# The last of 23 chunks leaves the sorted expert path, and two normalizations share one GpSimd power

**Profile.** The page is one execution under the profiler, slowest core; times in us unless marked ns, Lnnn a source line. Parts: engine busy times, 40 slices in busy tenths (PEclk is TensorE's granted clock), DMA queues, the critical chain, the costliest instruction groups (busy, mean ns, idle before and its releaser), DMA issues. The chain is left out here.

```text
span 755.0 us, 12584 instructions
## 1 busy us (share of the span) xinstructions
PE 539.1 (71%) x3196; PEld 484.7 (64%) x3196; DVE 461.1 (61%) x1935; ACT 234.6 (31%) x644; POOL 451.9 (60%) x485
## 2 busy tenths in 40 slices
PE   2694567673887887679996898779996975989200
PEld 2683456672777686568885887668886864978100
DVE  4676787567465666846875556846645671676322
ACT  2511322202344333333443342324332331434000
POOL 6512376615477773446776666436777775777674
PEclk9797557665698876779997787879989897999655
DMA  7298100110866642196785665178887875999221
GB/s 146 50 305 237 33 26 24 35 29 26 297 206 205 189 145 71 42 312 196 238 260 154 202 203 167 49 241 284 277 264 235 256 233 187 374 343 322 91 80 63
DMA packets 91613, 133.97 MB, mean 177 GB/s; under 512 B 15538, under 2 KB 62890, under 8 KB 91542
## 3 DMA queue, kind: packets, MB, share of 16 engines
q1 hardware_dynamic: 79542, 110.41, 47.2%
q0 software_dynamic: 11520, 22.35, 9.4%
q10 hardware_dynamic: 480, 0.41, 0.4%
HBM read 97.02 MB, written 39.76 MB: 181 GB/s over the span
## 5 line engine op out<-in xcount | busy, mean ns | idle before, releaser
L1107 POOL DMA_INDIRECT xbuf<-x,pos x180 | 184.9, 1027 | 108.7 <-DVE pos L1429 52.8
L671 PE MATMUL gu<-space 128*128 128x256 f32 (+1 forms) x1032 | 233.9, 368 | 10.5 <-DVE space L1610 10.5
L1121 POOL DMA_INDIRECT gat<-ybuf,ypos x180 | 178.7, 993 | 63.4 <-issue 54.5
L1610 DVE SCALAR_TENSOR_TENSOR space<-gu,space 128x256 f32<-128x256 f32 (+1 forms) x258 | 106.6, 418 | 167.3 <-ACT space L999 95.6
L999 ACT ACTIVATE space<-gu,space 128x256 f32<-128x256 f32 (+1 forms) x258 | 109.6, 426 | 284.0 <-PE gu L671 280.0
L671 PEld LDWEIGHTS gu<-space 128*128 128x128 f32 x1032 | 178.0, 215 | 28.5 <-DVE space L1610 12.7
L671 PE MATMUL dn<-space 128*128 128x128 f32 x796 | 127.1, 303 | 23.4 <-DVE space L1610 23.2
L671 PEld LDWEIGHTS dn<-space 128*128 128x128 f32 x796 | 118.6, 216 | 33.8 <-DVE space L1610 29.5
L1055 POOL TENSOR_TENSOR rs<-ve,nhalf 128x4 f32<-128x4 f32 (+2 forms) x39 | 40.6, 1041 | 48.7 <-DVE ve L1344 45.3
L843 PE MATMUL xTp<-cst,space 128*128 128x128 f32 x199 | 48.8, 306 | 24.2 <-DMA space<-xbuf 20.6
L671 PE MATMUL mx<-mixT,yT 128*128 128x128 f32 x128 | 33.7, 422 | 26.1 <-DVE rank L1418 15.5
(11 more groups left out here) (205 smaller groups left out, 696.9 us busy)
## 6 DMA issues: line engine op xcount, KB each, us to landing
space<-wall SPq DMA_DIRECT2D x129, 450.0 KB, 4.8
space<-xbuf SPq DMA_DIRECT2D x70, 128.0 KB
ybuf<-space SPq DMA_DIRECT2D x70, 128.0 KB
xt<-in_txt_dram SPq DMA_DIRECT2D x16, 256.0 KB, 4.9
xbuf<-zero_rows SPq DMA_DIRECT2D x4, 1024.0 KB, 11.3
out_dram<-gat SPq DMA_DIRECT2D x16, 256.0 KB
space<-xbuf SPq DMA_DIRECT2D x59, 64.0 KB
ybuf<-space SPq DMA_DIRECT2D x59, 64.0 KB
```

Of the source, the lines that this page charges most:

```text
L671: return nc.tensor.matmul(o, l, r, start=a, stop=z_)
L1107: nc.gpsimd.indirect_dma_start(out=xbuf, out_offset=bass.IndirectOffsetOnAxis(pos[0:p, c:c + 1], 0), in_=x2[n % NX2][0:p, m // 2 * D:(m // ...
L1121: nc.gpsimd.indirect_dma_start(out=gat[b][0:p, (k * W4 + j) * D:(k * W4 + j + 1) * D], out_offset=None, in_=ybuf[g], in_offset=bass.Indire ...
L1610: V.scalar_tensor_tensor(hid[q % 4][:, 0:cols(k)], gu_ps[q % 3][:, SLOT:SLOT + cols(k)], wts[k % NW][:, W_B + HT + t:W_B + HT + t + 1], si ...
```

**Old kernel.**

| | us |
|---|---|
| median of three runs | 760.39 |
| lowest and highest | 760.33 and 765.33 |
| the profiled execution, its own time | 756.8 |
| its span, first to last instruction | 755.0 |

**Task.**

```python
h = tok(x, gamma, beta, W, b)                 # two channels and 4 shifted copies, normalized, 8x8 patches
h = concatenate([h, txt], axis=1)             # (16, 681, 128)
h = h + attn(layernorm(h))                    # decayed cumulative sum over tokens, then a 128x128 mix
h = h + ffn(layernorm(h))

def ffn(x):                                   # 8 experts, the best 2 of them for each token
    topw, topi = top_k(x @ Wg, 2)
    comb[n, topi] = softmax(topw)             # weight of each expert for each token, else 0
    gu = einsum('nd,edh->enh', x, Wgu) + bgu  # 128 -> 2 x 256
    g, u = split(gu, 2)
    eo = einsum('enh,ehd->end', silu(g) * u, Wd) + bd
    return einsum('end,ne->nd', eo, comb)
```

**Change tried.** Groups 0 to 2 stay as they are; the last group has three chunks (19 to 21) in place of four. It then has 8 wide and 15 narrow tiles, 31 units; 125 sorted tiles are left of 129. Chunk 22 (DENSE), a text chunk, is no longer ranked, placed, scattered or gathered. In its place 16 dense tiles are added, two for each of the eight experts, each with 256 of its 512 tokens. Their input is x2T, the transposed chunk that already lies in SBUF for the logits, so they load only weights and need no transpose and no copy. dense_keep adds the bias and then, by two instructions of 128x128, the weighted rows to h1, the chunk's own tile; the weight of each token for each expert (tile share, zero where it did not choose it) is made by three small instructions (shares). One store writes the chunk at the end. A dense tile still has two gate_up, two silu, two hidden and one down, which are the same as for a wide tile.

The slots change with it: group 2's tiles now have slots 310 to 358, group 3's 358 to 389, the dense tiles 389 to 421, one expert's half in two slots. Group 1's gathers have slots 316 to 364, group 2's 364 to 405, group 3's 24 gathers 405 to 427.

The other part: norm1 and norm2 become norms in slot 10. Their tiles lie side by side, and one power of 8 columns and one product serve both where a text's first layernorm is due in the same iteration (16 iterations of 23); else 4 columns are done as before. VectorE sets the 8 columns once at the start.

```diff
-GROUPS = [(0, 4), (4, 12), (12, 19), (19, 23)]
+GROUPS = [(0, 4), (4, 12), (12, 19), (19, 22)]
+DENSE = CHUNKS - 1
+DENSE_TILES = E * W4 // SUB
...
+DENSE_FROM = TILE_TO[-1]
+DENSE_TO = DENSE_FROM + HT * DENSE_TILES
 GATHER_FROM = [b + GATHER_LAG for b in TILE_TO]
-GATHER_TO = TILE_TO[1:] + [TILE_TO[-1] + GATHER_LAG + 16]
+GATHER_FROM[-1] = DENSE_FROM + GATHER_LAG + 10
+GATHER_TO = GATHER_FROM[1:] + [DENSE_TO + GATHER_LAG]
...
+            def load_expert(k):
+                e, part_of = dense_of(k)
+                wait(sp, W.y_row_ok, k - NW + 1)
+                sp.dma_start(wts[k % NW][:, :], wall[e, :, :]).then_inc(wts_in[k % NW], 16)
...
+            sp.wait_ge(W.dense_ok, DENSE_TILES)
+            sp.dma_start(out[item(DENSE), T_IMG:T, :].rearrange("(p j) d -> p j d", j=W4),
+                         h1_of(DENSE).rearrange("p (j d) -> p j d", j=W4)).then_inc(gat_out[DENSE % NG], 16)
...
+            def dense_gate_up(k, t):
+                q = k * HT + t
+                e, part_of = dense_of(k)
+                if t == 0:
+                    pe.wait_ge(wts_in[k % NW], 16 * (k // NW + 1))
+                    pe.wait_ge(W.x2T_ok, DENSE + 1)
+                wait(pe, W.h_ok, q - 2)
+                for half in range(2):
+                    c0 = half * HID + t * P
+                    last = mm(gu_ps[q % 3][:, half * SLOT:(half + 1) * SLOT], wts[k % NW][:, c0:c0 + P],
+                              x2T[:, part_of * SLOT:(part_of + 1) * SLOT], True, True)
                 last.then_inc(W.gu_ok, 1)
...
-            def norm2(n):
-                p, w = parts(n), width(n)
+            def norms(n):
+
+                text = n - AT["norms"][0] + AT["text_var"][0]
+                both = text < CHUNKS and is_text(text)
                 wait(pool, W.x2_ok, n)
-                rstd(rs2, ve2, w, W.ve2_ok, W.rs2_ok, n + 1, p)
+                if both:
+                    b = item(text)
+                    wait(pool, W.z_ok, b)
+                    pool.wait_ge(W.ve1_ok, b + 1)
+                    pool.wait_ge(W.nm1_ok, b + 1)
+                    pool.wait_ge(W.seen_zero, 4)
+                pool.wait_ge(W.ve2_ok, n + 1)
+                p, c0, c1 = (P, 0, 2 * W4) if both else (parts(n), W4, W4 + width(n))
+                tt(rs[0:p, c0:c1], ve[0:p, c0:c1], nhalf[0:p, c0:c1], ALU.pow).then_inc(W.rs_ok, 1)
                 pool.wait_ge(W.nm2_ok, n + 1)
-                pool.wait_ge(W.rs2_ok, n + 1)
-                tt(sh2[0:p, 0:w], nm2[0:p, 0:w], rs2[0:p, 0:w], ALU.mult).then_inc(W.sh2_ok, 1)
+                pool.wait_ge(W.rs_ok, n + 1)
+                tt(sh[0:p, c0:c1], nm[0:p, c0:c1], rs[0:p, c0:c1], ALU.mult).then_inc(W.sh_ok, 1)
...
-                    if s in SCATTER_SLOTS and 0 <= i < CHUNKS:
+                    if s in SCATTER_SLOTS and 0 <= i < DENSE:
                         scatter(i, SCATTER_SLOTS.index(s))
...
+            def dense_keep(k):
+
+                e, part_of = dense_of(k)
+                row = yrow[k % NYB]
+                dve.wait_ge(W.dn_ok, k + 1)
+                dve.wait_ge(wts_in[k % NW], 16 * (k // NW + 1))
+                if k - NYB < TILES:
+                    dve.wait_ge(yrow_out[k % NYB], stored_before(k - NYB))
+                V.tensor_tensor(row.rearrange("p (s d) -> p s d", s=SUB), dn_ps[k % 2][:, 0:SUB * D].rearrange("p (s d) -> p s d", s=SUB),
+                                wts[k % NW][:, W_BD:W_COLS].unsqueeze(1).to_broadcast([P, SUB, D]), ALU.add).then_inc(W.y_row_ok, 1)
+                dve.wait_ge(W.y_row_ok, k + 1)
...
+                for c in range(SUB):
+                    j = part_of * SUB + c
+                    h1 = h1_of(DENSE)[:, j * D:(j + 1) * D]
+                    last = V.scalar_tensor_tensor(h1, row[:, c * D:(c + 1) * D], share[0][:, j * E + e:j * E + e + 1], h1, ALU.mult, ALU.add)
+                last.then_inc(W.dense_ok, 1)
```

123 lines of the change are left out of this document (82 added, 41 removed).

**Effect.** The edit saved 4.2% of the run time.

The changed kernel took 727.44 us in the median of four runs (725.49 to 736.38), beside 760.36 us before: a ratio of 0.958, with a 95% interval of 0.9489 to 0.967. The forecast was 734.0 with a range of 724 to 747. The profiled execution took 727.47 us, its span is 725.4 us, and the mean granted clock is 0.838. The total was near the forecast, but not by the terms that were forecast, as the parts show.

The account below looks back on a forecast made before the run. GpSimd's order of indirect DMAs was taken as the path to the end. Span 755.0 less 22.6 gave 732.4, less 3.5 for norms 729; the execution 730.8, with 0.47% for the median 734, range 724 to 747.

Parts of the forecast that it names:

- the term of the joined norms: Mostly ahead of group 1's first gather: one power of 8 columns saves 1.1 us in 16 iterations; 3.5 us gain taken.
- The upper bound of 10 us: The most the joined norms could gain, where GpSimd is the bound ahead of 513 us: 10 us.
- Part 1: From group 1's first gather to group 2's first: fewer scatters, less two waits, bring group 2's first gather 10.2 us earlier.
- The waits at chunks 20 and 21: GpSimd waits for row numbers ahead of these chunks' scatters: 6.7 us at chunk 20, 1.5 us at chunk 21.
- which this lead covers: Group 2's tiles end near 614 us, 8 us ahead of need, covering stores delayed about 6 us by opening loads.
- Part 2: From group 2's first gather to the end: 80 gathers at 1.26 us, no wait at group 3; span 732.4 us.
- The dense tiles: Beside the last gathers: 2.8 us of VectorE each with combines, 45 us for 16, started at 668, ending near 716.
- The cover: At the end: dense work hides with some 9 us to spare before the last combine, which starts no earlier than 725.
- Gathers beside the dense tiles: Last 24 gathers cost 1.26 us each; if each weighted add held one for 0.29 us, the end comes 9 us later.
- TensorE as the bound (a): Rival, chance 0.15: group 3's tiles end at 692.9 us, dense tiles follow for 42 us; median 745.5 us.
- More from the first half (b): Rival, chance 0.09: no wait at chunk 20 and norms bring their upper bound; span 716, median 721 us.
- The half clock (d): Rival, chance 0.02: TensorE at half clock through the dense tiles, 5.2 us each, ending at 782 us, slower than before.

Follow-up runs that it names:

- the second execution: The changed kernel unchanged, profiled a second time: group 1's first gather at 496.32 us, span 720.5 us; measured 729.9 us, ratio 0.9594.

**Why the prediction was right or wrong, point by point.**

- **What bounds the kernel** was right: GpSimd's indirect DMAs set the end, with a gather every 1.26 to 1.30 us. 79 steps were forecast as 99.6 us, and it was 716.18 - 616.50 = 99.7. With all dense tiles it is the bound by 1.4 us only.
- **Ahead of group 1's first gather** the sum failed by 7.3 us (3.5 forecast, 10.8 measured; in the second execution it is 16.9). One failed step is the term of the joined norms: "I take 3.5 us of gain, since the waits show that other engines are close behind". A power of eight columns had the duration that was forecast (1.7, measured 1.67), but the worth was counted as GpSimd's time saved, of which part is hidden, and it is instead what the engines behind it wait for. Alone the norms brought some 10 us in the median, with an interval from 5.7 that leaves out 3.5. In the changed kernel, taking them away cost 6 us beside the spread gathers (735.92 - 729.9), and 7 us where those were not spread (0.9742 - 0.9649, of 762), each by intervals that overlap. The upper bound of 10 us was near; the value taken was too low.
- **A term was missing.** The end of group 0's gathers was moved by one line of the diff, and no part of the prediction prices it. It takes chunk 1's combine from ahead of chunk 16's row numbers to behind them. Alone it brought 9 us in the median (0.9822 to 0.9935), and 9 beside the joined norms in the kernel before (0.9873 - 0.9757, by intervals that do not overlap). Taken away from the changed kernel it costs 4 us (0.9649 - 0.9594, of 761), by intervals that overlap. How much of the 7.3 us belongs to each of the two is therefore open.
- **Part 1** was 5.6 us and not 10.2. The waits at chunks 20 and 21 were 6.8 us together where 8.2 were forecast. The failed step is "which this lead covers": the last stores did stand behind some 7 us of loads, about as worked out, and these cost nothing, since the tiles ended at 606.3 us (forecast 614) and the last store was issued by 610.26, as GpSimd got there. But the landing took another 6 us among these loads, and the prediction had no term for it. The 6.2 us of waiting is the error, and moving four of six loads behind the stores took 5 of them away.
- **Part 2** was 13.2 us where 12.4 were forecast. No wait at group 3 and 24 gathers fewer by eight were right.
- **The dense tiles** took 3.05 to 3.13 us each with their combines, not 2.8, and the stretch from their first instruction to the last weighted add was 51.6 us (663.4 to 715.05), not 45 to 48. The failed step is the sum of VectorE's work alone: a combine also stops TensorE for 1.26 us, in three of four cases, because the hidden layers behind it are late, and the stop isn't made up. That they ended near the 716 of the forecast is luck, since they also began 4.6 us earlier than its 668. The cover was 1.4 us at the last combine, not 9. Of the difference 3.6 us are the longer stretch (51.6 and not 48), 2.2 the combine of chunk 20, which stands between the dense tiles and the last combine and was left out of the 9, and the rest is that the gathers came earlier by more than the dense tiles did. It showed as soon as the gathers came earlier, when the loads were moved.
- **Gathers beside the dense tiles.** The last 24 are 974 ns, the 57 gathers of the stretch before 951, most of them beside sorted tiles. By overlap, 43 of the last 80 run at the same time as a combine or a weighted add and are 25 ns longer than the others (968 and 943), some 1 us in all. The prediction's price for this, each weighted add holding a gather for its whole 0.29 us, was 9 us, and the trace bears out about a tenth of it. The Trainium skill (SBUF — State Buffer, section "Who interferes with whom") has a VectorE instruction with two SBUF inputs contend with a GpSimd instruction that reads SBUF. The same section says of tensor_tensor that it was not seen to stall a DMA, so the prediction's reading, which had a gather held, went further than the page. The trace, where the adds are scalar_tensor_tensor, agrees with that: the gathers are nearly free of them.
- **Rivals.** TensorE as the bound (a) did not come: it was done by 713.9 us (712 forecast), with the last gather behind it. More from the first half (b) came true in one of its two conditions, the norms above the value taken; the wait at chunk 20 came all the same. The half clock (d) did not come: 0.98 in the dense stretch.
- **The sum** came out 3.6 us too high in the span because a term that was too small and one that was missing (7.3 us, and 0.8 in part 2) were partly offset by one that was too large (4.6 us). That it is no more is luck: the errors have opposite signs. The span of the second execution is 8.5 us under the 729 of the sum. With neither norms nor spread, the groups and the dense chunk brought 19.7 us, 14.9 to 24.5, where 22.6 were forecast; that interval includes the forecast, and the trace has 17.5.

What stays open is where the 9 us of the spread alone lie, since its one trace has a stretch to chunk 16 as long as before, and the profiled execution of the kernel before was, with 756.8 us, itself 4 to 6 us under the medians of 760.8 to 762.7 that it had in four later measurements.

**What to carry to other kernels.**

Before pricing a change to a fixed order, list every entry that each changed table moves, in the groups that the change isn't about too: here one line moved a combine past the row numbers of another chunk. A transfer that a waiting engine needs has to be ahead of the loads in its queue, and its landing time is to be taken among those loads, not from a quiet place. A stretch between two marks has to include the place to which a wait can move. Work that is to be hidden beside a long chain is costed with the stops that it causes between engines; pieces that fit the gaps between other instructions did away with the stops here.
